# Two batches per step, a convolution split twice, and a neighbour product on float32 operands

## What was changed

A step now holds two batches, a and b, and the eight steps are unrolled. The convolution is split a second time: nine products of 4 or 5 taps (41 in all, before 26 per batch), each over both batches at once (2 x 128 or 2 x 130 columns), in three passes as before. The neighbour product runs once on float32 `msg` and `e`; the two halves of both are gone. The support product has the adjacency as the stationary side, in 16 products of 128 columns, and so comes out by rows; the transposes behind it are gone. The 3 distance features come with the `msg` product (132 columns), and the distance factors are made by 4 small transposes. Two fronts stand ahead of the first step.

```diff
+PRODUCTS = [(0, 0), (0, 1), (1, 0), (1, 1), (SUM, SUM), (SUM, 0), (SUM, 1), (0, SUM), (1, SUM)]
+TAP_COUNT = [5, 5, 5, 5, 4, 4, 5, 4, 4]
+ALL_TAPS = 41
+WIDTH = [128, 128, 128, 128, 130, 130, 128, 130, 130]
...
             def front_support(n):
                 for t in range(T):
-                    last = pe.matmul(bank_p[:], xt[:, t, :], adj_sb[par][:, t, :], start=t == 0, stop=t == T - 1)
+                    for j in range(T):
+                        last = pe.matmul(bank_s[:, tile(t)], adj_sb[n % 4][:, j, tile(t)], xt[:, j, :], start=j == 0,
+                                         stop=j == T - 1)
...
-            def conv_part(b, p, which):
-                out_ap = (bank_p[:, 0:COMMON], bank_c[:, 0:HALF], bank_c[:, HALF:N])[p]
...
+            def product(k, index, which):
+                p, g = PRODUCTS[index]
+                out_ap = both(product_bank[index], index)
+                w = conv_lo if which == 1 else conv_hi
+                v = h_lo if which == 2 else h_hi
...
+                for s in range(taps):
+                    last = pe.matmul(out_ap, w[:, FIRST_TAP[index] + s, :], v[:, p, g, :, s:s + WIDTH[index]],
+                                     start=which == 0 and s == 0, stop=which == 2 and s == taps - 1)
...
-                passes(bank_y[:], small_hi[:, 1, :], small_lo[:, 1, :], xh[:], xl[:]).then_inc(S["se_done"], 1)
...
-                    ins = passes(bank_y[:], msg_hi[:, k, :], msg_lo[:, k, :], am_hi[:, k, :], am_lo[:, k, :],
-                                 start=k == 0, stop=k == T - 1)
...
+            def nmp(b, t):
+                pe.wait_ge(S["am_done"], T * b + t + 1)
+                ins = pe.matmul((bank_s if i else bank_y)[:], msg[:, k, :], e[:, i, t, :], start=t == 0, stop=t == T - 1)
...
+            keep_clock(10)
+            front_support(0)
+            keep_clock(3)
+            front_support(1)
+            keep_clock(10)
+            front_x1t(0, bank_d[0])
+            front_x1t(1, bank_d[1])
...
+            def step(k):
+                main_conv1(a)
+                main_msg(a)
+                main_conv1(b)
+                main_msg(b)
+                if more:
+                    front_support(c)
+                main_factors(a)
+                product(k, P10, 0)
+                if k > 0:
+                    tail_rows(pa)
+                dist(a, 0)
...
+                product(k, PC1, 2)
+                nmp(a, 3)
+                gate_x(a, 1)
+                nmp(b, 0)
+                gate_x(a, 0)
...
+                gate_c(b, 2)
+                gate_n(b, 0)
+                gate_n(b, 1)
+                gate_n(b, 2)
...
+            for k in range(PAIRS):
+                step(k)
...
 # VectorE before the first step
+            series_of(0)
+            log_in(0)
+            art_out(0)
+            log_in(1)
+            series_of(1)
+            art_out(1)
+            channel_vectors()
+            filter_level1()
...
+            filter_level2()
...
 # VectorE and GpSimd, behind the products of the convolution
+            def conv_x(k, a):
+                pool.tensor_tensor(cv[:].rearrange("p b (g a q) -> p b g a q", g=2, a=2)[:, :, :, a, :],
+                                   u[:, :, a:a + 256].rearrange("p b (q g) -> p b g q", g=2),
+                                   x1t[k % 2][:].rearrange("p b (g a q) -> p b g a q", g=2, a=2)[:, :, :, a, :], ALU.add)
...
-            def main_amlo(b, t):
-                dve.wait_ge(S["amhi_done"], at(b, T, t + 1))
-                dve.tensor_tensor(am_lo[:, t, :], e[:, t, :], am_hi[:, t, :].bitcast(F32), ALU.subtract)
```

More of the change, by code:

```diff
@@ L26, with build @@
 ARTANH_MAX = float(np.float32(1 - 1e-07))
[L29 to L36, removed]
+SUM = 2
+COLS = 134
+LEFT = 2
+DATA = slice(LEFT, LEFT + 128)
+PRODUCTS = [(0, 0), (0, 1), (1, 0), (1, 1), (SUM, SUM), (SUM, 0), (SUM, 1), (0, SUM), (1, SUM)]
+TAP_COUNT = [5, 5, 5, 5, 4, 4, 5, 4, 4]
+FIRST_TAP = [0, 5, 10, 15, 20, 24, 28, 33, 37]
+ALL_TAPS = 41
+WIDTH = [128, 128, 128, 128, 130, 130, 128, 130, 130]
+P00, P01, P10, P11, CC, C0, C1, PC0, PC1 = range(9)
+KINDS = 8
+ROWS = KINDS * SE
+SIDE = 32
+WAVES = [0, 2, 4, B]
+CHUNKS = 6
+CHUNK = 2
+BY_VECTOR = 4
 SERIES_BELOW = 0.25
 SERIES = [1.0 / (2 * k + 1) for k in range(8)]
[L42 to L81, removed]
+(V_G1, V_B1, V_M1, V_V1, V_G2, V_B2, V_M2, V_V2, V_IR, V_IZ, V_IN, V_HR, V_HZ, V_HN) = range(14)
+N_VEC = 14
+(W_SC1, W_BI1, W_SC2, W_BI2, W_HR, W_HZ, W_HHN) = range(7)
+W_VE, W_RSTD = 7, 9
+N_DER = 11
+def build(nc, x, adj_t, w_conv2, w_gru, w_small, vectors, b_ms, ident_in, out):
     with ExitStack() as ctx:
@@ L162, in build, with over @@
+        def over(name, other, shape):
+            place = ExitStack()
+            first = sb(name, shape, where=place)
+            place.close()
+            return first, sb(other, shape, F32R)
+        gru_st, gru_lo = over("gru_st", "gru_lo", [128, 9, 128])
+        filt, conv_lo = over("filt", "conv_lo", [128, ALL_TAPS, 128])
+        h, h_lo = over("h", "h_lo", [128, 3, 3, 2, COLS])
+        ms = sb("ms", [128, 2 * T, MS])
+        cv, xc_lo = over("cv", "xc_lo", [128, 2, N])
         prep = ExitStack()
+        w2_st = sb("w2_st", [128, TAPS, 128], where=prep)
@@ L217, in build @@
-        S = {n: sem(n) for n in names}
[L219 to L233, removed]
+        e = sb("e", [128, 2, T, N])
@@ new lines, in build, with features, tile, both @@
+        S = {n: sem(n) for n in names}
+        xr_dram = x.rearrange("b (p t) d -> b p t d", t=T)
+        adj_dram = adj_t.rearrange("b (p t) i -> b p t i", t=T)
+        out_dram = out.rearrange("b (p t) d -> b p t d", t=T)
+        def features(side):
+            return uv[:, :, SIDE * side:SIDE * side + ROWS].rearrange("p t (c k) -> p t c k", k=KINDS)
+        def tile(t):
+            return slice(t * 128, (t + 1) * 128)
+        def both(bank, i):
+            half_of = 256 * (i in (P01, P11))
+            return bank[:, half_of:half_of + 2 * WIDTH[i]].rearrange("p (b c) -> p b c", b=2)
@@ L271, in _, with store @@
+            def store(b, first=0, last=T):
+                sp.wait_ge(S["out_done"], T * b + last)
+                sp.dma_start(out_dram[b][:, first:last, :], y_out[b % 2][:, first:last, :]).then_inc(S[f"stored{b % 2}"], 16)
+            load_x(0)
             sp.dma_start(vec[:], vectors).then_inc(S["prep_vec"], 16)
-            sp.dma_start(rows[:], rows_const).then_inc(S["prep_rows"], 16)
-            load_adj(0, 0)
-            load_x(1, 1)
+            load_x(1)
+            load_adj(0)
@@ new lines, in _ @@
+            load_adj(3)
+            load_x(2)
+            load_x(3)
+            for c in range(3, CHUNKS):
+                load_ahead(c)
+            for k in range(PAIRS):
+                if k < PAIRS - 2:
+                    load_x(2 * k + 4)
+                    load_adj(2 * k + 4)
+                if k > 0:
+                    store(2 * k - 2)
+                    store(2 * k - 1)
+                if k < PAIRS - 2:
+                    load_x(2 * k + 5)
+                    load_adj(2 * k + 5)
@@ L395, in _ @@
-            step(B - 1, 1, front=False)
-            for part in PARTS:
-                tail_pow(B - 1, part)
+            front_xt(2)
+            filter_shared()
+            def step(k):
+                a, b, c, d = range(2 * k, 2 * k + 4)
+                pa, pb = a - 2, b - 2
+                more = k < PAIRS - 1
+                sums(a)
+                if k > 0:
+                    tail_x(pb)
+                sums(b)
+                if more:
+                    front_pow_norm(c)
+                if k > 0:
+                    tail_pow(k)
+                if more:
+                    front_xt(d)
+                if 0 < k < PAIRS - 2:
+                    front_xt(c + 2)
+                if more:
+                    front_pow_norm(d)
+                conv_x(k, 0)
+                conv_x(k, 1)
+                if more:
+                    front_pow_rstd(k + 1)
+                if k == 0:
+                    roots(2)
+                tail_x(a)
+                if k == 0:
+                    front_xt(4)
@@ L574, in step @@
-                if early:
-                    squares_ahead(b, 3)
-                if with_logs:
+                if more:
+                    front_x1(c)
+                conv_high(a)
+                conv_high(b)
+                nmp_high(a)
+                if more:
+                    front_x1t(c, bank_d[0])
+                    front_x1(d)
+                tail_r(a)
+                tail_h(b)
+                nmp_high(b)
+                tail_n(a)
+                if more:
+                    front_x1t(d, bank_d[0])
@@ L629, in _ @@
-            tail_out(B - 2, 0, 8 * (B - 1) - 8)
-            for part in PARTS:
-                tail_out(B - 1, 1, 8 * (B + 1) - 24, part)
+            for k in range(PAIRS):
+                step(k)
+            tail_r(B - 1)
+            tail_z(B - 1)
+            tail_n(B - 1)
```

(246 more changed lines are left out.)

1340 lines of the change are left out of this document (646 added, 694 removed).

## The computation

```python
# front: x1 = layernorm(x + project(expmap0(adj @ logmap0(x))))
h = relu(bn1(conv1(xT)))                       # 1x1 convolution, 128 channels
x_conv = relu(bn2(conv2(h)) + xT)              # 17 taps along the 512 nodes
s = x @ w_se.T + b_se                          # 3 features
dist = sq[:, :, None] + sq[:, None, :] - 2 * s @ sT
A = exp(-dist)
msg = relu(x @ w_msg.T + b_msg)
x_nmp = A @ msg                                # the neighbour product
r, z, n = GRU gates of [x_conv, x_nmp] and x   # 9 products of 128x128 with 128x512
out = layernorm(x + (1 - z) * n + z * x)
```

## Where the time went without the edit

| | before |
|---|---|
| median of 3 runs | 466.49 us (466.37 to 467.07) |
| profiled execution | 466.88 us, span 465.1 us |
| TensorE (PE) busy | 446.0 us, 96% of the span, 2516 matrix products |
| VectorE (DVE) busy | 370.0 us, 80% |
| ScalarE (ACT) busy | 341.9 us, 74% |
| GpSimd (POOL) busy | 145.4 us, 31% |
| chain that ended last | PE 86%, DVE 7%, ACT 3%, DMA 2% |

### Profiler output for the unedited kernel

One profiled execution on the slowest core, in us unless ns is written; L12 is line 12 of the kernel. 1 busy time (PEld: TensorE's weight loads), 2 busy tenths in 40 slices (PEclk: granted clock), 3 DMA queues, 4 the chain that ended last, 5 costly groups with the idle time before them and its releaser, 6 DMA issues.

```text
span 465.1 us, 7897 instructions
## 1 busy us (share of the span) xinstructions
PE 446.0 (96%) x2516; PEld 362.8 (78%) x2516; DVE 370.0 (80%) x1000; ACT 341.9 (74%) x821; POOL 145.4 (31%) x140
## 2 busy tenths in 40 slices
PE   7889999899999999999999999999999999999891
PEld 3349888697988879797887879798887979788780
DVE  4787588997969878696977879696987869697765
ACT  5799997788769595857859585776959585785834
POOL 2240464423234142422324142322414242232301
PEclk9999999999999999999999999999999999999996
DMA  8640702030221203031121204012121303000001
GB/s 256 243 146 1 225 2 92 17 119 0 51 86 45 90 23 112 0 96 40 45 90 45 90 0 135 0 52 83 45 90 30 106 0 108 27 23 0 25 0 45
DMA packets 29406, 31.24 MB, mean 67 GB/s; under 512 B 1232, under 2 KB 19408, under 8 KB 29264
## 3 DMA queue, kind: packets, MB, share of 16 engines
q1 hardware_dynamic: 29392, 31.08, 20.8%
HBM read 26.88 MB, written 4.19 MB: 67 GB/s over the span
## 4 chain that ended last, share of the span: by engine, by line
PE 86%; DVE 7%; ACT 3%; DMA 2%; issue 1%; SPq 1%; ACTq 0%; POOL 0%; DVEq 0%; POOLq 0%
PE bank_c L1022 21%; PE bank_p L988 10%; PE bank_p L1022 10%; PE bank_a L979 5%; PE bank_a L978 5%; PE bank_a L980 5%; PE bank_y L978 4%; PE bank_y L980 4%; PE bank_y L979 4%; PE bank_a L1028 4%; PE bank_w L1049 3%; DMA w_st<-in_w_conv 2%; PE bank_x L1001 1%; PE bank_p L978 1%; PE bank_p L979 1%; PE bank_p L980 1%
## 5 line engine op out<-in xcount | busy, mean ns | idle before, releaser
L988 PE MATMUL bank_p<-adj_sb,xt 128*128 128x512 f32 x128 | 57.7, 594 | 2.1 <-POOL xt L330 1.5
L519 ACT ACTIVATE am_hi<-e 128x512 fp32r<-128x512 f32 x64 | 39.7, 638 | 25.1 <-DVE e L850 25.1
L452 ACT ACTIVATE x_rows<-y,nbias,rstd 128x128 f32<-128x128 f32 x64 | 26.4, 484 | 35.0 <-DVE nbias L764 34.9
L363 POOL TENSOR_TENSOR rstd<-ve,neg_half_pow 128x4 f32<-128x4 f32 (+1 forms) x17 | 16.5, 971 | 113.7 <-DVE ve L759 113.7
L352 POOL TENSOR_TENSOR rstd<-ve,neg_half_pow 128x4 f32<-128x4 f32 x16 | 22.0, 1372 | 85.7 <-DVE ve L759 85.7
L1022 PE MATMUL bank_c<-h_hi,conv_hi 128*128 128x256 f32 x288 | 46.7, 306 | 0.7 <-DVE h_lo L814 0.7
L1022 PEld LDWEIGHTS bank_c<-h_hi,conv_hi 128*128 128x128 f32 x288 | 37.5, 189 | 8.1 <-issue 7.2
L988 PEld LDWEIGHTS bank_p<-adj_sb,xt 128*128 128x128 f32 x128 | 23.1, 190 | 26.0 <-issue 26.0
L850 DVE TENSOR_TENSOR e<-e,adj_sb 128x512 f32<-128x512 f32 x64 | 42.3, 683 | 0.7 <-ACT e L515 0.7
L854 DVE TENSOR_TENSOR am_lo<-e,am_hi 128x512 fp32r<-128x512 f32 x64 | 41.1, 683 | 0.8 <-ACT am_hi L519 0.7
L1022 PE MATMUL bank_c<-h_lo,conv_hi 128*128 128x256 f32 x288 | 41.0, 287 | 0.0
(11 more groups left out here) (189 smaller groups left out, 1253.0 us busy)
## 6 DMA issues: line engine op xcount, KB each, us to landing
adj_sb<-in_adj_t SPq DMA_DIRECT2D x16, 1024.0 KB, 5.3
x_rows<-in_x SPq DMA_DIRECT2D x16, 256.0 KB, 2.9
out<-y_out SPq DMA_DIRECT2D x15, 256.0 KB, 2.3
w_st<-in_w_conv SPq DMA_DIRECT2D x1, 1088.0 KB, 9.7
gru_st<-in_w_gru SPq DMA_DIRECT2D x1, 576.0 KB, 7.8
x_early<-in_x SPq DMA_DIRECT2D x2, 256.0 KB, 7.6
bmsg<-in_b_msg SPq DMA_DIRECT2D x1, 256.0 KB, 13.5
out<-y_out SPq DMA_DIRECT2D x2, 128.0 KB, 1.8
```

Source lines behind the costliest of these rows:

```text
L452: act.activation(x1_rows[par][:, t, :], y1[:, t, :], ACT.Identity, bias=nbias1[:, t:t + 1], scale=rstd1[:, t:t + 1]).then_inc(S["x1_done"], 1)
L519: act.activation(am_hi[:, t, :], e[:, t, :], ACT.Copy).then_inc(S["amhi_done"], 1)
L988: last = pe.matmul(bank_p[:], xt[:, t, :], adj_sb[par][:, t, :], start=t == 0, stop=t == T - 1)
```

## On the chip

The kernel now needs 7.9% more time.

The changed kernel took 503.85 us (median of 4 runs, 500.61 to 505.71) against 466.48 us (466.37 to 467.07) for the kernel before in the same comparison: a ratio of 1.079, 95% interval 1.072 to 1.086. It is slower by 37 us, where 442 us had been forecast. The profiled execution of the changed kernel spans 503.3 us, of before 465.1 us.

A forecast was written before the change was run, and what follows sets the result against it. PE, busy for all of 110 us, was taken to set the time: 466.5 - 31 saved + 4 stall + 6 start + 2 drain = 447, taken as 442 us, 8 in 10 between 429 and 459.

The forecast's parts named there:

- the sum of 447: Whole kernel: 466.5 - 31 + 4 + 6 + 2 = 447 us, taken as 442 since PE's idle at the pair's joints may be nearly nil.
- the 4 us of stall: Steady pairs: 0.5 us of stall a pair, counted as 4 us in all.
- The work saved on TensorE: PE's products per batch: convolution 2.0 us and distance features 0.7 less, dearer products against it; net 1.9 to 2.0, about 31 over sixteen.
- The dearer neighbour product: Neighbour product on PE: four float32 products at 3.4 us against twelve passes at 2.8, 0.6 us more a batch.
- only 0.5 us of stall a pair: Steady pairs: long waits behind the convolution have the other batch's products beside them, so 0.5 us a pair.
- 6 us more: Start: two fronts, both series and the second filter level stand ahead of the main part on VectorE, 6 us more than 29.77.
- dense: First pair: with filters and sums ahead beside it, called dense; no time of its own in the sum.
- The end, given 2 us: End of the kernel: the last pair drains about 2 us longer.
- The strongest way to the other side: Pair's joints: PE stalls behind the ninth product's chain to the gates, 5 us a pair, 40 in all, about 480; slower 0.12.

## Review

### Why the prediction was wrong

The forecast was 442 us, faster; measured were 503.85 against 466.48 us. The main cause of the slowdown is the stretch up to the end of the first pair, with the one-time work in it: 28 us of the 38 by which the span grew. The main part begins at 46.2 us instead of 29.8, and the first two batches take 64.2 us instead of 52.5. The steady pairs, whose gain was to pay for that, were 5 us slower over six pairs instead of some 20 faster, because TensorE waits there, and in most of them then runs for some 3 us at half its clock. With these put right as far as was tried (the sums ahead left out, the start put in another order with one more bank, GpSimd held back) the kernel took 473.81 us, against 466.10 for the kernel before beside it. That took back 7.9 us of the start and 7.7 of the first pair; the other 12.6 us there were not put to a test.

Of the 62 us between forecast and measurement, the windows give about 25 to the six steady pairs, 15 to the first pair, 10.5 to the start and 6.5 to the last pair; 5 more are the step from the sum of 447 to 442, which took back more than the 4 us of stall that the sum held.

The work saved on TensorE was forecast nearly rightly. 1.9 to 2.0 us a batch, about 31 us, stood in the sum; in a steady pair of the changed kernel PE is busy for 49.6 us at full clock, against 53.2 us a pair before (319.0 / 6): 1.8 a batch. The dearer neighbour product, forecast at 0.6 us a batch, measured 0.66: put alone into the kernel before it cost 10.6 us in 16 batches (476.70 against 466.10 us), with VectorE and ScalarE relieved of their halves and nothing gained from it, since PE was busy for all of a window of 100 us.

The step that failed most is "only 0.5 us of stall a pair". Measured were 3.1 us of waiting in a steady pair, plus 1.5 us of slow products in most pairs.
"6 us more" for the start was too little by 10. The prediction saw both series and the second filter level on VectorE, but not that both support products go through one bank: the second waited 6.4 us for VectorE's sum of batch 0, which stood behind the channel vectors and the first filter level, and then took 6.25 us at the lower clock instead of 3.7. With that sum put ahead of the filters alone, the main part began at 42.3 us, since the filters' copies on GpSimd then held up the next root; with a second bank, both sums ahead and the filters behind them, at 38.4.

The first pair was called "dense" and given no term; it cost 11.7 us. PE idled 5.0 us in it behind a sum of the convolution on VectorE, which stood behind sums of squares for later batches and behind a wait of 3.5 us for ScalarE, which in turn was waiting for the load of those batches. It idled 2.9 us more for the low half of the gates' weights, and with the slower clock (0.88 in the mean) its products took 54.7 us where a steady pair needs 49.6. Without the sums ahead and their loads the first wait was gone, the second stayed, the first pair took 56.9 us and the kernel 495.72 us.

The end, given 2 us, took 5.1. The trace shows PE idle there for 5.8 us before the distance features of the last pair and for 7.0 us before its last tail; with GpSimd held back the first of these was 2.7 us. The second was put to no test.

The strongest way to the other side that the prediction named was stalls of 5 us a pair at the joints: its size was about right (3.1 of waiting and 1.5 of clock), its place was not. It put them behind the ninth product; that chain kept up (PE waited for nothing behind it over four steady pairs), and the wait came at the head of the pair.

What stays open: of the remaining 7.7 us against the kernel before, the start's share (8.6 us) was not divided further; and leaving out the sums ahead drops work that the kernel before does without an idle moment of PE, so it shows what they cost here, not what a better place for them would win.

### What to carry to other kernels

When TensorE sets the time, a change that lightens it is worth its saving only if no new wait opens; look for the wait first where a short chain crosses engines, and price each instruction there with what its neighbours do at that moment, not with its mean. Work that is done once has to be laid beside products as carefully as the steady loop: here a unit of two batches put two fronts and two support products ahead of the first product instead of one, and the main part began 16.5 us later. An idle stretch of TensorE costs more than its length when the clock falls behind it: here 1.5 us on top of 2.3.

### What the runs showed of the hardware

Small VectorE instructions, on 24 or 48 columns, each ended within 0.1 us of the GpSimd instruction beside them, and so took 0.95, 1.29, 0.73 and 0.99 us in place of 0.18 to 0.21. One float32 product of 512 columns cost 0.86 us against 0.69 for three rounded passes, so here the split by hand is the cheaper way on TensorE; it is paid on the other engines, which in the kernel before had room for it. And products added to TensorE, whose results are thrown away, made a kernel faster by 6 us (503.85 to 497.72).
